# A graph network of four layers on one core: TensorE's fetch of the shared row one group ahead, and a seventh slot for the dense passes

### What is the reference?

```python
edge_index = jnp.stack([src, dst])
h = jnp.maximum(_layernorm(x, axis=-1), 0.0)
x = x + _L0_gnn_ref(h, L0_gnn_weight_r, src, dst, edge_type_8)
h = jnp.maximum(_layernorm(x, axis=-1), 0.0)
x = x + _L1_gnn_ref(h, L1_gnn_W_attn, L1_gnn_b_attn, L1_gnn_w_out, src, dst)
h = jnp.maximum(_layernorm(x, axis=-1), 0.0)
x = x + _L2_gnn_ref(h, edge_index, edge_weight, ...)
h = jnp.maximum(_layernorm(x, axis=-1), 0.0)
x = x + _L3_gnn_ref(h, src, dst, edge_weight, L3_gnn_weight, L3_gnn_bias)

# the attention layer, on edges:
hc = jnp.tanh(jnp.concatenate([feat[src], feat[dst]], axis=-1) @ W_attn.T + b_attn)
e = hc @ w_out
alpha = softmax of e over the edges of one dst
z = jax.ops.segment_sum(alpha[:, None] * feat[src], dst, num_segments=N)
# the Chebyshev layer and the last one, on edges:
jax.ops.segment_sum(w[:, None] * x[src], dst, num_segments=n)
```

### Which lines change?

In the attention loop TensorE fetches the grid of the next group between the look-up of this group and the turning of this group's row. VectorE's `pick_row` moves from behind the group's addition to ahead of it, and its one-hot rows move from ahead of the addition to behind it, one group further on. The waits that keep the single row and the single grid whole go along with it. Beside that, the edge columns in SBUF (indices, weights, scores, flags) are laid out in one piece of memory that is used as a seventh 2 MB slot once they are dead, for the dense passes and as a fifth row slot for the last layer.

```diff
@@ -54,8 +54,8 @@
     WHOLE = NB // GT
     ZERO_STEPS = WHOLE * GT
     VB = N // P
-    SLOTS = 6
-    TURN_SLOTS, ROW_SLOTS = (2, 3), (4, 5, 0, 1)
+    SLOTS = 7
+    TURN_SLOTS, ROW_SLOTS = (2, 3), (4, 5, 6, 0, 1)
     SLOT = 8 * BANK
     QUADS = P // 32
     FIRST, UPPER, LAST = 8, 6, 3
@@ -173,18 +173,30 @@
         hT_att, _ = carve(big, NB * R * D, [NODES])
         hT_att = hT_att[0:D]
 
-        slot_mem, at = carve(big, 0, [SLOTS, SLOT])
+        slot_mem, at = carve(big, 0, [SLOTS - 1, SLOT])
         Tx1, _ = carve(big, at, [NB, D])
         support, at = carve(big, at, [EB, D])
         assert at <= T * D
 
-        idx_src = sb("idx_src", [P, T], I32)
-        col_local = sb("col_local", [P, T])
+        edge_cols = 4 * T + TC * P + 1 + 5 * T
+        edge_mem = sb("edge_mem", [P, max(edge_cols, SLOT)])
+        idx_src, cols_at = carve(edge_mem, 0, [T], I32)
+        col_local, cols_at = carve(edge_mem, cols_at, [T])
+        col_weight, cols_at = carve(edge_mem, cols_at, [T])
+        score, cols_at = carve(edge_mem, cols_at, [T])
+        same_flags, cols_at = carve(edge_mem, cols_at, [TC * P + 1])
+        block_at, cols_at = carve(edge_mem[0:1], cols_at, [T], I32)
+        whole, cols_at = carve(edge_mem[0:1], cols_at, [T])
+        link, cols_at = carve(edge_mem[0:1], cols_at, [T])
+        carries, cols_at = carve(edge_mem[0:1], cols_at, [2, T])
+        assert cols_at == edge_cols
+
+        def slot(n):
+
+            return edge_mem[:, 0:SLOT] if n % SLOTS == SLOTS - 1 else slot_mem[:, n % SLOTS]
         col_upper = sb("col_upper", [P, T], BF16)
         col_fine = sb("col_fine", [P, 2 * IT])
         upper_ring = [sb(f"upper_ring{h}", [P, H], I32) for h in range(2)]
-        col_weight = sb("col_weight", [P, T])
-        score = sb("score", [P, T])
 
         dup_val = sb("dup_val", [P, T + 2 * H])
         idx_by_src = sb("idx_by_src", [P, T], I32)
...
@@ -613,7 +620,7 @@
                             cells = region_cells(g, part, QUADS * P).rearrange("(q p) x -> p q x", p=P)
                             x = len(blocks_in(g)) * w
                             at = j * QUADS * GT * w
-                            sp.dma_start(slot_mem[:, n % SLOTS, at:at + QUADS * x].rearrange("p (q x) -> p q x", q=QUADS),
+                            sp.dma_start(slot(n)[:, at:at + QUADS * x].rearrange("p (q x) -> p q x", q=QUADS),
                                          cells[:, :, 0:x]).then_inc(slot_here[n % SLOTS], 16)
 
             def load_to_turn():
@@ -627,7 +634,7 @@
                         sp.wait_ge(slot_done, freed_at(n))
                     else:
                         sp.wait_ge(cells_turned, i - len(ROW_SLOTS) + 1)
-                    sp.dma_start(slot_mem[:, row_slot(i), 0:QUADS * x].rearrange("p (s x) -> p s x", s=QUADS),
+                    sp.dma_start(slot(row_slot(i))[:, 0:QUADS * x].rearrange("p (s x) -> p s x", s=QUADS),
                                  cells[:, :, 0:x]).then_inc(slot_here[row_slot(i)], 16)
 
             sp.dma_start(X[:, 0:NFULL, :], ins["x"][0:NFULL * P, :].rearrange("(b p) d -> p b d", p=P)
@@ -934,7 +941,7 @@
 
             def take_row(it, h):
 
-                act.wait_ge(row_turned, it * 2 + h + 1)
+                act.wait_ge(row_turned, it * 2 + h + 2)
                 act.activation(found_row_t[0:D, :], row_t_bank, ACT.Copy).then_inc(row_taken, 1)
                 act.wait_ge(row_made, it * 2 + h + 1)
                 act.activation(rows2[h][:, FETCHED, :], row_bank, ACT.Copy).then_inc(row_put, 1)
@@ -944,7 +951,7 @@
                     act.wait_ge(gathered["att"][h], (it + 1) * (16 * FETCHED))
                     if not last:
                         copy_indices(idx_src, it + 1, h, idx_copied["att"])
-                    act.wait_ge(row_put, it * 2 + h + 1)
+                    act.wait_ge(row_put, it * 2 + h + 2)
                     act.activation(edge_rows[:, bass.ds(it * (2 * H) + h * H, H), 0:D], rows2[h][:, :, D:2 * D],
                                    ACT.Copy).then_inc(rows_kept, 1)
                     act.wait_ge(bank_read, it * 2 + h + 3)
@@ -957,6 +964,7 @@
                     elif not last:
                         take_row(it + 1, 0)
 
+            act.sem_inc(row_put, 1)
             take_row(0, 0)
             with act.Fori(0, IT - 1) as it:
                 attention_step(it, False)
@@ -1071,6 +1079,7 @@
 
             def fetch(it, h):
 
+                pe.wait_ge(onehot_ready["att"], it * 2 + h + 1)
                 pe.wait_ge(grid_read, it * 2 + h + 1)
                 nodes = Hn[:, :, :].rearrange("p b d -> p (b d)")
                 for at in range(0, COARSE * D, BANK):
@@ -1084,6 +1093,7 @@
             def turn_row(it, h):
 
                 pe.wait_ge(row_picked, it * 2 + h + 1)
+                pe.wait_ge(row_put, it * 2 + h + 1)
                 pe.matmul(row_t_bank, found_row, ident[:, :], start=True, stop=True, skip_group_check=True).then_inc(row_turned, 1)
                 pe.wait_ge(row_taken, it * 2 + h + 1)
                 pe.matmul(row_bank, found_row_t[0:D, :], w_beside[0:D, :], start=True, stop=True, skip_group_check=True
@@ -1095,21 +1105,30 @@
                     for i in range(2):
                         m = pe.matmul(found[h][:, i * BANK:(i + 1) * BANK], zeros[:, 0:P], zeros[:, :], start=True, stop=True)
                     m.then_inc(slot_free[key], 1)
-                with pe.Fori(0, IT) as it:
+
+                def look_step(it, last):
+
                     for h in range(2):
                         _, at = nc.values_load_multi_w_load_instructions(
                             block_at[0:1, bass.ds(it * (2 * H) + h * H, H)], engines=[PE_ENGINE],
                             min_val=0, max_val=NB - 1,
                             skip_runtime_bounds_check_because="a node's block, below NB")
-                        pe.wait_ge(onehot_ready[key], it * 2 + h + 1)
-                        fetch(it, h)
                         pe.wait_ge(bank_read, it * 2 + h + 1)
                         for u in range(H):
                             there = attend_dst[:, :, :].rearrange("p b c -> p (b c)")[:, bass.ds(at[u] * D, 2 * D)]
                             m = pe.matmul(found[h][:, u * 2 * D:(u + 1) * 2 * D], onehot_t[h][:, u * P:(u + 1) * P], there,
                                           start=True, stop=True, skip_group_check=True)
                         m.then_inc(slot_free[key], 1)
+                        if h == 0:
+                            fetch(it, 1)
+                        elif not last:
+                            fetch(it + 1, 0)
                         turn_row(it, h)
+
+                fetch(0, 0)
+                with pe.Fori(0, IT - 1) as it:
+                    look_step(it, False)
+                look_step(IT - 1, True)
 
             def rows_times(out, half, rows_, cells):
 
...
@@ -1467,6 +1486,7 @@
 
                 dve.wait_ge(fine_ready, it * 2 + h + 1)
                 dve.wait_ge(grid_done, it * 2 + h + 1)
+                dve.wait_ge(row_turned, it * 2 + h + 1)
                 dve.tensor_tensor(grid_hot, grid.rearrange("p (f d) -> p f d", d=D),
                                   fine_hot[:, h, :].unsqueeze(2).to_broadcast([P, COARSE, D]), ALU.mult).then_inc(grid_read, 1)
                 dve.wait_ge(grid_read, it * 2 + h + 2)
@@ -1781,18 +1801,21 @@
             dve.wait_ge(table_stored["att"], 16)
             dve.tensor_copy(w_beside[0:D, 0:D], w_attn_t[:, 0, :])
             dve.tensor_copy(w_beside[0:D, D:2 * D], ident[0:D, 0:D]).then_inc(grid_read, 1)
-
-            onehot_rows("att", local_here, 0, 0)
+            dve.sem_inc(row_turned, 1)
+
+            for h in range(2):
+                onehot_rows("att", local_here, 0, h)
             pick_row(0, 0)
-
-            def score_step(it, last):
+            onehot_rows("att", local_here, 1, 0)
+
+            def score_step(it, left):
                 for h in range(2):
                     if h == 0:
-                        onehot_rows("att", local_here, it, 1)
-                    elif not last:
-                        onehot_rows("att", local_here, it + 1, 0)
+                        pick_row(it, 1)
+                    elif left > 0:
+                        pick_row(it + 1, 0)
                     dve.wait_ge(gathered["att"][h], (it + 1) * (16 * FETCHED))
-                    dve.wait_ge(row_put, it * 2 + h + 1)
+                    dve.wait_ge(row_put, it * 2 + h + 2)
                     dve.wait_ge(slot_free["att"], it * 2 + h + 3)
                     dve.wait_ge(upper_ready, it * 2 + h + 1)
                     both = found[h].rearrange("p (t w d) -> p t w d", t=H, w=2)
@@ -1804,10 +1827,8 @@
                     dve.wait_ge(bank_read, it * 2 + h + 3)
                     dve.wait_ge(rows_kept, it * 2 + h + 1)
                     dve.sem_inc(rows_free["att"], 1)
-                    if h == 0:
-                        pick_row(it, 1)
-                    elif not last:
```

(23 more changed lines are left out.)

### What does the profiler show before the change?

The page is one execution under the profiler, slowest core; times in us unless marked ns, Lnnn a source line. Parts: engine busy times, 40 slices in busy tenths (PEclk is TensorE's granted clock), DMA queues, the critical chain, the costliest instruction groups (busy, mean ns, idle before and its releaser), DMA issues.

```text
span 2534.8 us, 28402 instructions
## 1 busy us (share of the span) xinstructions
PE 1366.5 (54%) x7625; PEld 961.2 (38%) x7639; DVE 1094.3 (43%) x2805; ACT 236.7 (9%) x551; POOL 1197.8 (47%) x1329
## 2 busy tenths in 40 slices
PE   4555556555512565656556530111111899779977
PEld 2444545454502333334333320100000899435523
DVE  7555565455504354545455421100000676400488
ACT  2000000000000121222212110000000111000200
POOL 1666666666671355555565577676777000000000
PEclk8777677777755687778787765555555898899989
DMA  5454444454200222222222200000000001897988
GB/s 175 142 157 135 134 152 129 140 155 148 52 0 0 68 63 62 63 60 62 58 65 64 60 20 1 0 0 0 0 0 0 0 0 73 346 372 292 380 305 332
DMA packets 161013, 270.50 MB, mean 107 GB/s; under 512 B 51230, under 2 KB 107354, under 8 KB 157914
## 3 DMA queue, kind: packets, MB, share of 16 engines
q1 hardware_dynamic: 119338, 231.41, 25.6%
q0 software_dynamic: 38400, 37.91, 6.8%
q10 hardware_dynamic: 3248, 0.82, 0.1%
HBM read 213.61 MB, written 56.42 MB: 107 GB/s over the span
## 4 chain that ended last, share of the span: by engine, by line
PE 30%; issue 27%; another core or an unknown queue 19%; POOL 9%; DVE 8%; DMA 4%; ACT 2%; POOLq 0%; DVEq 0%; ACTq 0%; SPq 0%
PE acc L1046 11%; POOL rings L774 9%; PE acc L1116 8%; PE acc L1079 5%; DMA rings<-relation_rows,idx_ring 2%; DVE big L1957 2%; DMA big<-pairs_by_src 2%; PE acc L1089 1%; PE acc L1109 1%; PE acc L1068 1%; DVE stage_mem L1473 1%; ACT rings L954 1%; DVE stage_mem L1470 1%; DVE rings L1529 0%
## 5 line engine op out<-in xcount | busy, mean ns | idle before, releaser
L1046 PE MATMUL acc<-rings 128*65 128x128 f32 x3328 | 558.7, 324 | 575.8 <-issue 416.5
L1046 PEld LDWEIGHTS acc<-rings 128*65 128x65 f32 x3328 | 451.5, 167 | 638.6 <-issue 623.2
L774 POOL DMA_INDIRECT rings<-relation_rows,idx_ring x416 | 409.1, 983 | 278.1 <-issue 120.5
L774 POOL DMA_INDIRECT rings<-attention_rows,idx_ring x364 | 357.0, 981 | 346.2 <-DVEq L1806 146.2
L791 POOL DMA_INDIRECT pairs_by_src<-fed_val,fed_idx x416 | 407.0, 978 | 148.9 <-issue 119.7
L1529 DVE TENSOR_SCALAR rings<-iota_bf,col_local,score 128x256 f32<-128x256 bf16 x416 | 139.1, 409 | 366.0 <-remote 201.1
L1079 PE MATMUL acc<-Hn,rings 128*128 128x512 f32 (+2 forms) x416 | 234.3, 727 | 44.4 <-issue 42.8
L824 POOL DMA_INDIRECT big<-support_rows,ext_node x4 | 3.8, 961 | 453.7 <-DMA support_rows<-big 452.8
L1116 PE MATMUL acc<-big,attend_mem 128*64 128x512 f32 x700 | 166.4, 610 | 9.0 <-DMA big<-pairs_by_src 9.0
L1079 PEld LDWEIGHTS acc<-Hn,rings 128*128 128x128 f32 x416 | 107.2, 271 | 160.9 <-issue 153.7
L1505 DVE TENSOR_SCALAR rings<-iota_bf,col_local 128x256 f32<-128x256 bf16 x416 | 153.4, 369 | 15.5 <-issue 15.5
(11 more groups left out here) (302 smaller groups left out, 1349.7 us busy)
## 6 DMA issues: line engine op xcount, KB each, us to landing
big<-pairs_by_src SPq DMA_DIRECT2D x54, 2048.0 KB, 11.9
pairs_by_src<-zeros SPq DMA_DIRECT2D x24, 1792.0 KB
big<-key_rows SPq DMA_DIRECT2D x52, 512.0 KB
rings<-local_rows SPq DMA_DIRECT2D x52, 256.0 KB
big<-pairs_by_src SPq DMA_DIRECT2D x12, 1024.0 KB, 12.5
rings<-relation_rows,idx_ring POOLq DMA_INDIRECT x416
pairs_by_src<-fed_val,fed_idx POOLq DMA_INDIRECT x416
relation_rows<-big SPq DMA_DIRECT2D x5, 1280.0 KB, 10.0
```

What stands on the lines that cost most here:

```text
L774: pool.indirect_dma_start(ring[h][:, u, 0:width], None, table, bass.IndirectOffsetOnAxis(ap=idx_ring[h][:, u:u + 1], axis=0),).then_inc(ga ...
L1046: m = pe.matmul(node_sums[:, bass.ds(at[u] * P + w * P, P)], rows[h][:, u, :], onehot[h][:, u, w * P:(w + 1) * P], start=False, stop=False ...
```

### What were the times without the change?

| what | value |
|---|---|
| time, median of 3 runs | 2531.15 us (2528.98 to 2541.48) |
| time of the profiled execution | 2536.98 us |
| its span | 2534.8 us |
| mean granted clock of TensorE | 0.733 of full speed |
| busy: PE, PEld, DVE, ACT, POOL | 54%, 38%, 43%, 9%, 47% |
| HBM read, written | 213.61 MB, 56.42 MB |

### What happened to the run time?

Slower: a run takes 1.7% more time than it did.

The whole change takes 2585.24 us (median of 10 runs, 2552.03 to 2611.33); the kernel before, in runs beside it, 2530.48 us. The ratio is 1.0174, with a 95% interval of 1.0132 to 1.0217: slower by 1.7%, some 44 us (55 us by the medians). A ratio in this document leaves out the runs over 1.5% above the fastest of their kernel, a median does not, so the two differ by up to 0.6%. The forecast was 2518 us and a range of 2450 to 2536 us.

A forecast was written before the change was run, and what follows sets the result against it. The prediction took GpSimd's pause to set the attention loop and TensorE's waits for loads to matter in the dense pass. From 2531 us it took 3 (loop), 6 (dense pass) and 4 (last layer): 2518 us, range 2450 to 2536.

The forecast's parts named there:

- 3 us from the attention loop: Attention loop: shortening GpSimd's pause brings 0 to 0.3 us in each of 26 iterations, some 3 us.
- 10 us from the seventh slot: Dense pass and last layer: 2 MB more room moves loads forward, 6 us and 4 us off.
- strongest case against its own forecast: Attention loop: one-hot rows (1.2 us) delay TensorE's fetch; 1 us more per iteration gives 2545 us; slower had chance 0.14.
- The step on ScalarE's wait: Attention loop: the gathers themselves impose ScalarE's wait for the turned row, so an earlier row waits just as long.
- 6 us off the first dense pass: First dense pass, TensorE waiting for loads: one more 2 MB load at 332 GB/s moves 6 us forward.
- 4 us off the last layer: Ahead of the last layer: one more row slot moves 6 us, of which VectorE's transposes leave about 4 us.

### Why was the prediction wrong?

The prediction was 2518 us, faster than the 2531 us of before by 3 us from the attention loop and 10 us from the seventh slot. The kernel took 2585 us. The attention loop here is the stretch in which GpSimd gathers rows for the attention layer; the weighted sums are the matmuls that follow it.

**The main cause is one that the prediction did not look at: where the edge memory put the block numbers.** The sum had no term for the edge columns' new place, and that is the step that failed. TensorE loads eight block numbers, 32 bytes, into registers ahead of each group of eight tiles. Before, they began at an address that is a multiple of 64 bytes. In the new piece of memory they stand behind flags of 513 words, so each load begins 4 bytes past a multiple of 32. With that, TensorE rests 0.66 or 1.03 us before every group of 32 matmuls of the weighted sums behind the last scatter, which ran without any rest before (0.109 us per matmul); behind the last scatter 1427 matmuls took 207 us, where 1487 had taken 172 us. Two runs show the address as the cause, one from either side. The kernel before with those numbers moved on by one word took 0.84% (21 us) more than before and had the same two pauses. The whole change with 15 words of padding, which puts them on a multiple of 64 bytes, took 2533.7 us, 1.7% (42 us) less than without, and had none. Over 0.109 us for each matmul left behind the last scatter, the sums took 7 to 10 us more in the profiles of the four kernels with aligned numbers and 47 to 54 us more in the four with numbers one word off, so the pauses cost some 40 us in each. That the kernel before lost 21 us and not 40 goes with fewer matmuls left there (1312, not 1487); why fewer were left isn't shown. The prediction took the edge memory for a matter of room alone; the diff shows the odd length, `TC * P + 1`, right in front of a tensor from which an engine loads registers.

The Trainium skill, "SBUF — State Buffer", section "Operand start alignment", says that an operand must start at a multiple of its element size, 4 bytes for int32. This case agrees: the int32 block numbers at 4 bytes past a multiple of 32 were loaded as they should be. It cost time all the same, 42 us in the whole kernel. The Trainium skill, "DMA: Bandwidth & Descriptors", section "Latency and other measured facts", gives about 600 ns as the floor of a register load (`tensor_load`). The pause of 0.66 us is close to it, but no run here times the load by itself, and with aligned numbers the same loads left no pause.

**The second cause: VectorE stands behind a load that is released too late.** The prediction's strongest case against its own forecast had the one-hot rows standing between the ring's release and TensorE's fetch, at 1 us per iteration and 2545 us. The place was right, but what stood there was mainly the load of the row indices that the one-hot rows are made from. The change makes the one-hot rows of a group two steps ahead, right behind the addition, but the load that they read is still released only when the look-up that used the old one-hot rows has ended. It is read about 4 us after its issue (issued at 1166.41 us, read at 1170.47 us), and VectorE, which takes its instructions in order, doesn't multiply, reduce or pick meanwhile. VectorE waited 291.6 us for it in 48 waits, against 2.0 us before. In six of them, 102.6 us together, SyncE issued the load only 12 to 16 us after the look-up's end, as in this iteration, whose look-up had ended at 1154.21 us; so part of this price is a stall of SyncE, whose cause isn't shown. With the load released by the one-hot rows that last read its buffer, that wait was 5.1 us, and with the alignment mended in both the kernel fell from 2533.7 to 2511.7 us (0.7%, 18 us by the ratios). The time from the first to the last attention gather fell from 654 to 628 us.

**The step on ScalarE's wait held, as far as single profiles tell.** The prediction read from one iteration that ScalarE takes the turned row only after the gathers have stopped, so that an earlier pick brings nothing. With both faults mended the row is turned earlier, and ScalarE takes it no earlier: in one iteration it lay 10.1 us (turned by 1168.49, taken at 1178.60 us), where it had lain 5.5 us before (1205.37 to 1210.86 us); over all long waits the medians are 9.1 and 5.5 us. The gathers span 628 us against 629 us before, and ScalarE still waits over 7 us 25 times in 26 iterations, each time until at most 2.8 us after the end of one of GpSimd's gathers. A gain of 3 us, as forecast there, is smaller than what profiles of this loop differ by. What holds ScalarE (and the SyncE queue, which often goes on in the same instant, as at 1165.88 us) isn't shown by any run. It isn't fixed either. In two kernels with the attention loop's code of before and block numbers one word off, GpSimd paused in nearly each group: the one with the seventh slot and the edge memory had 11 such waits and gathers over 584 us, the one with the block numbers moved alone 33 shorter ones and 625 us.

**The seventh slot was right in kind and half the size.** The forecast took 6 us off the first dense pass and 4 us off the last layer. From the end of the sums to the end of the kernel, the profiled executions with six slots took 395.7, 389.3 and 391.4 us, those with seven 386.3 to 388.7 us: 5 us on the mean, not 10. The first pass gave 4 of its 6 us: from the end of the sums to the end of TensorE's last long wait for a load it was 111.4 us before and 105.3 us after, on the mean 109.3 us with six slots and 105.4 us with seven. It lost its wait of 15.56 us, but the second wait stayed (24.39 us, now 23.64 us). What follows, the last layer among it, took 282.8 us on the mean with six slots and 281.7 us with seven, so that the term of 4 us isn't to be seen.

**The sum.** By the ratios, against the kernel before: 42 us for the address and 18 us for the late load, less 16 us (0.64%) that the change brings once both are mended, make the 44 us. Of those 16 us the profiles place 5 us in the dense passes. The other 11 us are not placed; in the mended kernel fewer matmuls were left behind the last scatter (1359 against 1487, 0.109 us each, an estimate of 14 us), which may be part of it.

### What carries over to other kernels?

When small tensors are packed into one piece of memory, look up who reads each of them: here an odd length ahead of the numbers that an engine loads into registers put its 32-byte loads off their alignment, and cost a pause per load in a loop that is bound by that engine. When work is moved ahead in an in-order queue, follow each thing that it reads back to the event that releases its load, and move that event ahead as well. A loop whose code is untouched can still lose time to a change of layout, so compare stages that the diff doesn't name too.

### What did the runs show of the hardware?

- A register load of eight words at an address 4 bytes past a multiple of 32 left a rest of 0.66 and 1.03 us in turn before each group of 32 matmuls; where the eight words began at a multiple of 32, 1472 matmuls ran on end in 160.92 us. Other offsets were not tried.
- While GpSimd issued the last scatters of the kernel before, one each 1.27 us, the other engines hardly moved: from 1850 to 1960 us VectorE was busy for 5.35 us and ScalarE for 1.29 us, and from 1901 us on TensorE ran single matmuls of the weighted sums with 1.7 to 3.2 us of rest between them, against 0.109 us each behind the scatter. Whether the scatter holds them up wasn't tested:

```profile
1965.77 0.97 POOL L791 DMA_INDIRECT pairs_by_src<-fed_val,fed_idx  x1 [0.30 <-issue]
...
1967.04 0.97 POOL L791 DMA_INDIRECT pairs_by_src<-fed_val,fed_idx  x1 [0.30 <-issue]
1967.70 0.37 PE L1046 MATMUL acc<-rings 128*65 128x128 f32 x1 [2.43 <-issue]
...
1970.51 0.37 PE L1046 MATMUL acc<-rings 128*65 128x128 f32 x1 [2.43 <-issue]
```

- In the attention loops of before and of after, ScalarE's waits of over 7 us for which the profile names no releaser ended at most 3.6 us after the end of a gather of GpSimd, often in the same instant as SyncE's; the last one, which runs into the scatter, took 35.2 and 19.3 us. The cause wasn't tested.
